# A router's product moved into the free places of an offset convolution's last round

## What was changed

In the two steps in which both a table is made and experts are computed, four of a strip's five offset parts (three in the first strip of a step) also take the router's product of the next expert patch: its two channel halves are units 18 and 19, in the two free places of the fifth round. The router's weights lie behind the offset weights, in columns 18 to 21, and the 0/1 matrix has 22 columns, so the sum gives offsets and logits together. The separate product is left out for these patches. To stand one slot before the sum, these parts move to slot 7 of a patch, the sums to slot 8; one part moves to slot 29, and the chunks of the table move too. The third mask is made in slot 5, and the next patch is normalized in slot 6. To make room, small tiles are joined: the per-strip row offset becomes a constant, the copy of the shift below a strip goes, with its instruction in each normalization, and the rank of the experts is read by broadcast.

```diff
+FOLD_PART_AT = [7, 16, 25, 29, 34]
+FOLD_ADD_AT = [8, 17, 26, 34, 35]
+FOLDED = (0, 1, 2, 4)
+LATE_PART_AT = [1, 16, 25, 29, 34]
+LATE_ADD_AT = [7, 17, 26, 34, 35]
+LATE_FOLDED = (1, 2, 4)
+FOLD_CHUNK_AT = [3, 10, 13, 19, 22, 31]
 PART_AT = [1, 12, 16, 21, 29]
 ADD_AT = [7, 16, 17, 25, 34]
 CHUNK_AT = [3, 9, 14, 19, 24, 31]
+MASKS_AT = [2, 4, 5]
+NORMALIZE_AT = 6
...
+def schedule(step, first):
+    if step.expert is None:
+        return PART_AT, ADD_AT, CHUNK_AT, ()
+    if first:
+        return LATE_PART_AT, LATE_ADD_AT, FOLD_CHUNK_AT, LATE_FOLDED
+    return FOLD_PART_AT, FOLD_ADD_AT, FOLD_CHUNK_AT, FOLDED
...
-GN_A, GN_B, GN_C = 4, 4, 3
+GN_A, GN_B, GN_C = 4, 4, 2
...
-            def part_round(j, i, strip, bank):
-                for kh in range(QUADS * i, min(QUADS * (i + 1), TAPS * HALVES)):
+            def part_round(j, i, strip, bank, fold=False):
+                units = TAPS * HALVES + (HALVES if fold else 0)
+                for kh in range(QUADS * i, min(QUADS * (i + 1), units)):
...
+                    pixels = strip[:, h, row:row + PATCH, col:col + PATCH] if k < TAPS else xn[:, h, :]
+                    mm = nc.tensor.matmul(bank[c:c + P // QUADS, 0:PIX], woff[:, kh, :], pixels,
+                                          start=(i == 0), stop=(kh + QUADS >= units))
...
-            def add_parts(g, j, parts, offs):
+            def add_parts(g, j, parts, offs, fold=False):
                 pe.wait_ge(part_copied, START + g + 1)
+                cols = COLS_OUT if fold else OFFS
                 for t in range(TILES):
-                    at = OFFS * (TILES * j + t)
-                    mm = nc.tensor.matmul(offs[:, at:at + OFFS], parts[:, P * t:P * (t + 1)], pick[:, :],
+                    at = COLS_OUT * (TILES * j + t)
+                    mm = nc.tensor.matmul(offs[:, at:at + cols], parts[:, P * t:P * (t + 1)], pick[:, 0:cols],
                                           start=True, stop=True)
-                if j == COLS - 1:
+                if fold:
+                    mm.then_inc(logits_done, 1)
+                elif j == COLS - 1:
                     mm.then_inc(offs_done, 1)
...
+                if expert_patch is not None:
+                    pe.wait_ge(xn_ready, HALVES * (expert_patch + 1))
...
-                if k == TAPS - 1 and not (last and j == COLS - 1):
+                if k == TAPS - 1 and not (last and j == COLS - 1) and not (fold and j < COLS - 1):
                     logits(g + 1, j + 1, False)
...
-                        if step.expert is not None and k == 7 and not (last and j == COLS - 1):
+                        if step.expert is not None and k == (7 if step.late_chain and first and j == 0 else NORMALIZE_AT) and not (last and j == COLS - 1):
                             normalize_patch(STRIPS * step.expert + s, j + 1, False)
...
-                            elif k == 2 or k == 4 or k == 6:
-                                mask_pixels(COLS * q + j, j, k // 2, False)
+                            elif k in MASKS_AT:
+                                mask_pixels(COLS * q + j, j, 1 + MASKS_AT.index(k), False)
```

More of the change, by code:

```diff
@@ L72 @@
 PART_ROUNDS = -(-TAPS * HALVES // QUADS)
+COLS_OUT = OFFS + EXPERTS
 PART_AT = [1, 12, 16, 21, 29]
+FOLD_PART_AT = [7, 16, 25, 29, 34]
[5 more added lines that the diff above has]
+FOLD_CHUNK_AT = [3, 10, 13, 19, 22, 31]
 ADD_AT = [7, 16, 17, 25, 34]
@@ L149, in build @@
 def build(nc, x, w_offset, w_deform, w_router, w_expert, w_shared, ident, group_mean, position,
-          strip_row, first_wins, sum_parts, out):
+          first_wins, sum_parts, out):
     chain_of = gn_chains()
@@ L168, in build @@
         posc = sb("posc", [P, 2, STRIP_TILES * TAPS])
[L169 to L172, removed]
+        woff = sb("woff", [P, (TAPS + 1) * HALVES, P // QUADS])
+        pick = sb("pick", [P, COLS_OUT])
         wdef = sb("wdef", [P, TAPS * HALVES, CH])
-        wrt = sb("wrt", [P, HALVES, EXPERTS])
+        wrt = woff[:, TAPS * HALVES:, OFFS:COLS_OUT]
         wexp = sb("wexp", [P, EXPERTS * HALVES, CH])
@@ L197, in build @@
         xm = sb("xm", [P, 2, HALVES, PIX])
-        top = sb("top", [P, TILES])
-        score = sb("score", [P, TILES, EXPERTS])
+        score_all = sb("score", [P, TILES + (TILES + 1) * EXPERTS])
+        top = score_all[:, 0:TILES]
+        order = score_all[:, TILES:TILES + EXPERTS]
+        score = score_all[:, TILES + EXPERTS:].rearrange("p (t e) -> p t e", e=EXPERTS)
         code = sb("code", [P, TILES], BF16)
-        mv = sb("mv", [P, HALVES, 2])
-        small = sb("small", [P, 3, HALVES])
+        small = sb("small", [P, 11, HALVES])
+        mv = small[:, 3:5, :]
         sq = small[:, 0, :]
-        gmv = sb("gmv", [P, HALVES, 2])
+        gmv = small[:, 5:7, :]
         gsq = sq
@@ L208, in build @@
         root = gvar
-        affine = sb("affine", [P, 4, HALVES])
-        scale_x, shift_x, scale_x1, shift_x1 = (affine[:, n, :] for n in range(4))
-        shift_below = sb("shift_below", [P, STRIPS, HALVES])
+        scale_x, shift_x, scale_x1, shift_x1 = (small[:, n, :] for n in range(7, 11))
         zero = small[:, 2, 0:1]
@@ L222, in build @@
         p_code = p_small[:, P:2 * P]
-        p_offs = p_small[:, 2 * P:2 * P + STRIP_TILES * OFFS]
+        p_offs = p_small[:, 2 * P:2 * P + STRIP_TILES * COLS_OUT]
         p_moe = pb("p_moe", [P, HALVES * PIX])
@@ L268, in build @@
         ROUTE = 4
-        ZEROED = 7
-        CONSTS = 8
+        ZEROED = 6
+        CONSTS = 7
         started = {
@@ L311, in build @@
         x_sums = p_table[:, 0, 0:2 * HALVES]
-        offs_banks = [p_turn[:, 0:STRIP_TILES * OFFS], p_offs]
+        offs_banks = [p_turn[:, 0:STRIP_TILES * COLS_OUT], p_offs]
         def spread_code(bank):
@@ L332, in _ @@
             sp.dma_start(posc[:, :, :], position).then_inc(consts_in, 16)
-            sp.dma_start(srow[:, :], strip_row).then_inc(consts_in, 16)
-            sp.dma_start(order[:, :, :], first_wins).then_inc(consts_in, 16)
-            sp.dma_start(wrt[:, :, :], w_router).then_inc(consts_in, 16)
+            sp.dma_start(order[:, :], first_wins).then_inc(consts_in, 16)
             sp.dma_start(pick[:, :], sum_parts).then_inc(consts_in, 16)
@@ L339, in _ @@
             sp.wait_ge(zeroed, ZEROED)
-            sp.dma_start(woff[:, :, 0:OFFS], w_offset).then_inc(consts_in, 16)
+            sp.dma_start(woff[:, 0:TAPS * HALVES, 0:OFFS], w_offset).then_inc(consts_in, 16)
+            sp.dma_start(wrt, w_router).then_inc(consts_in, 16)
             def rims():
@@ L407, in _ @@
             nc.gpsimd.memset(xin[:, :, SIDE + 1:SIDE + 2, :], 0.0).then_inc(zeroed, 1)
-            nc.gpsimd.memset(shift_below[:, :, :], 0.0).then_inc(zeroed, 1)
             nc.gpsimd.memset(zero, 0.0).then_inc(zeroed, 1)
@@ L498, in stage @@
                                          xin[:, h, bass.ds(PATCH * (s + 1) + 1, 1), :], ACT.Identity,
-                                         bias=shift_below[:, bass.ds(s, 1), h], scale=sc).then_inc(staged, 1)
+                                         bias=zero if s == STRIPS - 1 else shift_x[:, h:h + 1], scale=sc).then_inc(staged, 1)
             def normalize_patch(q, j, final):
@@ L552, in first_table_body, with wait_offsets @@
                         stage(0, piece, True)
+            def wait_offsets(step, s):
+                if step.expert is None:
+                    act.wait_ge(offs_done, STRIPS * step.table + s + 1)
+                else:
+                    act.wait_ge(logits_done, COLS * (STRIPS * step.expert + s + 1))
             def gn_take_root(chain):
@@ L568, in strip_body @@
                     return
+                part_at, _, chunk_at, _ = schedule(step, first)
                 for j in range(COLS):
@@ L575, in strip_body @@
                                 copy_val(q, l + 1)
[L576 to L579, removed]
+                        if step.table is not None and beside(chunk_at, l - 1) is not None:
+                            copy_chunk(STRIPS * step.table + s, beside(chunk_at, l - 1), p_table)
+                        if step.table is not None and beside(part_at, l - 1) is not None:
+                            copy_part(COLS * (STRIPS * step.table + s) + beside(part_at, l - 1), p_part, part[:, :])
                         if step.sample is not None and not (last and step.last_sample and l + 3 >= PAIRS):
@@ L595, in strip_body @@
                                     if step.table is not None:
-                                        act.wait_ge(offs_done, STRIPS * (step.table + 1))
+                                        wait_offsets(step, s)
                                     else:
@@ L602, in strip_body @@
                             elif not last and step.table is not None and 2 <= k < 2 + STAGE:
-                                act.wait_ge(offs_done, STRIPS * step.table + s + 1)
+                                wait_offsets(step, s)
                                 stage(s + 1, k - 2, False)
```

(93 more changed lines are left out.)

## The computation

```python
def _L0_conv_ref(x, w_off, w_deform):
    offsets = _offset_conv(x, w_off)            # 3x3, 256 -> 18 channels
    return _deform_conv(x, offsets, w_deform)   # 9 taps, bilinear, 256 -> 256

def _L1_conv_ref(x, Wr, We, Ws, top_k):
    t = x.transpose(0, 2, 3, 1).reshape(n, c)
    probs = jax.nn.softmax(t @ Wr, axis=-1)     # 4 experts
    vals, idx = jax.lax.top_k(probs, top_k)     # top_k is 1
    ...
    out = (routed + shared).reshape(b, h, w, -1).transpose(0, 3, 1, 2)

x = x + _L0_conv_ref(_gn(x), L0_conv_w_off, L0_conv_w_deform)
x = x + _L1_conv_ref(_gn(x), L1_conv_Wr, L1_conv_We, L1_conv_Ws, 1)
```

## The kernel as it stood

| | |
|---|---|
| median of 3 runs | 3363.62 us (3359.82 to 3365.86) |
| the profiled execution | 3365.99 us, its span 3364.2 us |
| mean granted TensorE clock | 0.986 |
| TensorE busy | 3175.2 us (94%) |
| VectorE busy | 2732.1 us (81%) |
| GpSimd busy | 1804.4 us (54%) |
| ScalarE busy | 1682.8 us (50%) |
| weight loads of TensorE (overlap its products) | 2641.9 us (79%) |

### One profiled run, no edit

The page is one execution under the profiler, slowest core; times in us unless marked ns, Lnnn a source line. Parts: engine busy times, 40 slices in busy tenths (PEclk is TensorE's granted clock), DMA queues, the critical chain, the costliest instruction groups (busy, mean ns, idle before and its releaser), DMA issues. The chain is left out here.

```text
span 3364.2 us, 57589 instructions
## 1 busy us (share of the span) xinstructions
PE 3175.2 (94%) x19496; PEld 2641.9 (79%) x19496; DVE 2732.1 (81%) x6951; ACT 1682.8 (50%) x3249; POOL 1804.4 (54%) x2312
## 2 busy tenths in 40 slices
PE   5698898988999999999999999999999999999999
PEld 3476676766788888887788888888878888888888
DVE  3588888879788888888888888888889989999643
ACT  3455555555554555554455454555545555555211
POOL 0266666656455555554555555555556666666100
PEclk9899999999999999999999999999999999999999
DMA  7899999999899999999899999999999999999301
GB/s 257 268 388 379 389 373 375 397 391 360 283 328 347 327 345 337 340 343 355 317 312 347 324 360 314 357 321 346 324 331 351 361 359 345 365 352 361 119 32 47
DMA packets 338739, 1087.36 MB, mean 323 GB/s; under 512 B 36816, under 2 KB 91632, under 8 KB 338192
## 3 DMA queue, kind: packets, MB, share of 16 engines
q0 software_dynamic: 259200, 943.83, 76.7%
q1 hardware_dynamic: 79248, 139.86, 11.6%
HBM read 1000.23 MB, written 83.33 MB: 322 GB/s over the span
## 5 line engine op out<-in xcount | busy, mean ns | idle before, releaser
L442 POOL DMA_INDIRECT corners<-table,entry x1800 | 1692.9, 940 | 1165.2 <-PE p_turn L633 716.9
L885 DVE SCALAR_TENSOR_TENSOR p_blend<-corners,weight,p_blend 128x256 f32<-128x256 f32 x3600 | 1493.6, 483 | 385.8 <-ACT p_blend L472 379.4
L649 PE MATMUL p_acc<-val,wdef 128*128 128x256 f32 x7200 | 1726.4, 383 | 0.0
L649 PEld LDWEIGHTS p_acc<-val,wdef 128*128 128x128 f32 x7200 | 1315.2, 193 | 143.0
L481 ACT ACTIVATE val<-p_turn 128x512 f32<-128x512 f32 x900 | 535.7, 595 | 1208.9 <-PE p_turn L633 1161.6
L472 ACT ACTIVATE p_blend<-corners,small,weight 128x256 f32<-128x256 f32 x1800 | 958.4, 563 | 196.4 <-DMA corners<-table,entry 159.6
L885 DVE SCALAR_TENSOR_TENSOR corners<-corners,weight,p_blend 128x256 f32<-128x256 f32 x1800 | 780.0, 475 | 0.0
L633 PE MATMUL p_turn<-idn,corners 128*128 128x128 f32 x3600 | 577.1, 281 | 133.1 <-DVE corners L885 118.7
L633 PEld LDWEIGHTS p_turn<-idn,corners 128*128 128x128 f32 x3600 | 427.7, 144 | 279.4 <-issue 195.1
L769 PE MATMUL p_moe<-xm,wexp 128*128 128x256 f32 x1800 | 469.3, 384 | 0.0
L769 PEld LDWEIGHTS p_moe<-xm,wexp 128*128 128x128 f32 x1800 | 335.2, 191 | 53.8 <-issue 12.8
(11 more groups left out here) (102 smaller groups left out, 1439.2 us busy)
## 6 DMA issues: line engine op xcount, KB each, us to landing
table<-turned SPq DMA_DIRECT2D x240, 224.0 KB
corners<-table,entry POOLq DMA_INDIRECT x1800, 6.2
xin<-x_in_dram SPq DMA_DIRECT2D x20, 1280.0 KB, 10.7
x<-x_in_dram SPq DMA_DIRECT2D x20, 1280.0 KB, 10.4
out_dram<-x SPq DMA_DIRECT2D x20, 1280.0 KB, 9.4
wdef<-w_deform_dram SPq DMA_DIRECT2D x1, 2304.0 KB, 9.6
table<-strip SPq DMA_DIRECT2D x8, 168.0 KB
wexp<-w_expert_dram SPq DMA_DIRECT2D x1, 1024.0 KB, 10.5
```

The source lines that it names most:

```text
L442: nc.gpsimd.indirect_dma_start(corners[:, local % RING, :], None, tables[step.sample][:, :], bass.IndirectOffsetOnAxis(ap=entry[j][:, t, k ...
L649: mm = nc.tensor.matmul(p_acc[g % 2][:, PIX * m:PIX * (m + 1)], wdef[:, HALVES * k + h, P * m:P * (m + 1)], val[:, l % 2, h, :], start=(k ...
L885: nc.vector.scalar_tensor_tensor(out=corners[:, unit, 0:CH] if c == 3 else acc, in0=corners[:, unit, CH * c:CH * (c + 1)], scalar=weight[j ...
```

## Forecast, written ahead of the run

TensorE was taken to set the pace in the two changed steps, so its saved time comes off nearly in full if VectorE follows. The gain, 31 - 5 + 1 - 6 = 21 us, gave 3343 us, range 3331 to 3359.

## On the chip

Run time stayed within half a per cent, down by 0.47%.

The changed kernel takes 3345.68 us, the median of four runs (3343.12 to 3348.1), against 3361.72 us for the kernel before (four runs, 3357.07 to 3365.86): 0.9953 of the time, with a 95% interval of 0.9936 to 0.9970. That is 16 us, or between 10 and 22.

What follows compares the result with a forecast made beforehand.

Steps and rivals of the forecast that it cites:

- What is removed: In the two folding steps, the separate logits product of 0.81 us is left out for 38 patches, saving 30.8 us.
- What is added: Four more matmuls in each of 38 fifth rounds cost between nothing and 10 us; the middle, 5 us, was taken.
- The instruction saved in each normalization: One instruction fewer in each normalization is worth perhaps 1 us.
- What is given back: Parts leaving slots 1 and 3 for slot 7 cover VectorE less: about 0.15 us new waiting a patch, 6 us.
- the danger that the prediction named: Crowded slots lose their cover: 40 patches at 1.5 us give back 60 us against 27, about 3395 us; slower, chance 0.09.

## Review

### Why the prediction was nearly right in its sum and wrong in two of its terms

Forecast were 3343 us, with 3331 to 3359 us as the range; measured were 3345.68 us. The forecast gain was 31 - 5 + 1 - 6 = 21 us, the measured one 16 us (10 to 22). The main cause of the outcome: TensorE sets the pace in the two steps that fold, the fold takes 31.0 us of work from it and adds 0.4 us, and 15 us of that come back as waits, two thirds of them in the last patch of each strip, where VectorE also prepares the offsets and comes too late. With the fold alone taken out again and every new slot kept, the kernel took 1.0001 of the time before (0.9989 to 1.0013), so nothing else of the change gained more than 4 us. (A strip is five patches of nine slots, counted from 0; ordinary strips are all but the fifth of a step.)

- **What is removed** was forecast at 0.81 us in 38 patches, 30.8 us. It was right: the router's products fall by 15.65 and 15.39 us in the two steps.
- **What is added** was forecast at 5 us, the middle between nothing and 10 us. This term was mis-sized: the parts grew by 0.38 us for 38 folds. The round with two products already lasted nearly as long as one with four.
- **The instruction saved in each normalization**, 1 us, can't be told from scatter: single executions differ by up to 4.6 us in steps that fold nothing.
- **What is given back** was forecast at 0.15 us a patch, 6 us, because the parts leave slots 1 and 3 and cover VectorE less there. This step failed in place and in size. Patches 2 to 4 lose no more after the change (0.1 to 0.3 us each) than before (0.2 to 0.4), so the moved cover costs nothing there. The new slots alone, with the fold taken out, cost about 3 us in the two steps, so the danger that the prediction named, 60 us lost in the crowded slots, did not come. What was missed is that the removed product was cover itself. In the last patch of a strip VectorE also prepares the offsets; it is late by slot 4, so TensorE waits, before as after. The trace before showed it: TensorE's turn waits 0.62 us for VectorE at the same place in each of the eight ordinary strips. The prediction took the waits inside a strip for occasional, from one of 0.39 us. The 0.81 us taken off just ahead of that patch come back nearly in full, with 0.3 us for the new slots, most likely for the third mask, which now delays a blend: the loss of the last patch grows from 1.28 to about 2.4 us in each ordinary strip, 10.5 us over the ten strips. With the last patch of each strip alone not folded the kernel took 0.9952 of the time before, beside 0.9953 with it folded, and its two steps grew by 0.9 us where 8.1 us of products stood in them again: ten of the 38 folds bring next to nothing. With VectorE's preparing moved out of slots 2 to 5 of that patch the kernel took 0.9901, and the patch lost 0.8 to 0.9 us. VectorE had 3.77 us idle just ahead of that patch but could not work ahead in it: its next blend needed a scaling by ScalarE, which stood behind a copy that waited for TensorE.
- **The rest of the 15 us**, near 5 us, lies in first patches and at the border of the first folding step. Part of it is seen: a folded part waits for the normalized pixels, 3.0 us in five waits. In one of them, ScalarE had waited 2.41 us for a gather and had then to scale and to normalize. The 2.5 us more in the three patches beside the load of the next image were not tried apart, though they come and go with the fold: with the fold taken out and the new slots kept, those patches lose about 14.5 us, as before. Why the other first patches lose more stays open.

That the sum came close is in part luck: the two wrong terms lie on opposite sides, 4.6 us too much for the added matmuls and 9 us too little for the waits.

### What to carry to other kernels

Work that fits into free column quarters of a round that runs anyway was nearly free here, 0.010 us for a product that took 0.81 us on its own, so such places are worth looking for. But before its time is counted as gain, look at each place from which it is taken: where another engine is late just behind it, the product was filler, and here only moving that engine's work brought the time. An average (VectorE 81% busy) does not show this; a wait that returns at the same place in every strip does, in one patch of five.

### What the runs showed of the hardware that was not expected

The idle time that the profile lists is less than what TensorE loses. Groups of TensorE by line in the second folding step (busy us, mean ns, idle before and its releaser), the kernel before:

```profile
L633 PE MATMUL p_turn<-idn,corners 128*128 128x128 f32 x900 | 139.5, 277 | 7.9 <-DVE corners L885 7.8
L663 PE MATMUL p_strip<-strip,woff 128*32 128x256 f32 x866 | 58.5, 387 | 0.0
```

and the changed kernel:

```profile
L657 PE MATMUL p_turn<-idn,corners 128*128 128x128 f32 x900 | 140.0, 276 | 10.2 <-DVE corners L920 9.9
L689 PE MATMUL p_strip<-strip,woff 128*32 128x256 f32 x866 | 58.7, 387 | 2.0 <-ACT xn L529 2.0
```

The listed idle grows by 4.3 us there, while 6.9 us of the work taken out come back in that step: 15.4 us of products taken out, less 0.2 us by which the parts grow, less the 8.3 us by which the step is shorter. A short wait hides behind the modelled end of the matmul ahead, and a turn that follows one takes longer. In the changed kernel's timeline the turn below starts 0.98 us after the expert product instead of 0.86, with no idle time listed, and takes 0.58 us to the next group instead of the usual 0.44:

```profile
2100.01 1.03 PE L799 MATMUL p_moe<-xm,wexp 128*128 128x256 f32 x4
...
2100.99 0.74 PE L657 MATMUL p_turn<-idn,corners 128*128 128x128 f32 x4
...
2101.57 1.89 PE L673 MATMUL p_acc<-val,wdef 128*128 128x256 f32 x8
```

The Trainium skill (Perfetto Trace Analysis, "Identifying the Most-Contended Engine") says that the busy share of matmuls is not a good measure of how close TensorE is to its roofline, since pipelined instructions look smaller in the trace. Here the share stayed at 94%, and in the two folding steps the busy time fell by 23.6 us where 30.7 us of work went; that supports the caution, but no run here tests the reason. What a wait costs is better read from start to start, against the same pair of groups elsewhere.
